# An eighth of a matrix checked in another stage, and blocks put before other tiles

**Trace summary.** How to read it: one execution, slowest core, us unless ns; L and a number is a source line. 1 busy time by engine, 2 the same in 40 slices (tenths; PEclk the granted TensorE clock), 3 DMA queues, 4 the chain that set the end, 5 groups by cost and what they waited for, 6 DMA issues and landing times. The chain is left out here.

```text
span 1448.9 us, 27640 instructions
## 1 busy us (share of the span) xinstructions
PE 1245.5 (86%) x8473; PEld 879.1 (61%) x8473; DVE 1213.3 (84%) x2351; ACT 606.4 (42%) x963; POOL 508.7 (35%) x273
## 2 busy tenths in 40 slices
PE   6399989999799999989999987679779888977664
PEld 3288878888578888878877765423334234333222
DVE  6989979995888888867765556799999999999996
ACT  6555544554111111122221346446726745673432
POOL 0000000000652222212110000188867867786882
PEclk8699999999999999999998998889999999999898
DMA  8379998997678888767766657478978887897992
GB/s 268 109 279 357 352 347 299 355 348 266 213 268 295 294 289 295 262 214 264 259 219 205 204 189 234 154 251 278 311 241 266 296 267 239 287 304 232 285 308 77
DMA packets 99964, 379.58 MB, mean 262 GB/s; under 512 B 11948, under 2 KB 25014, under 8 KB 91702
## 3 DMA queue, kind: packets, MB, share of 16 engines
q1 hardware_dynamic: 95720, 376.72, 76.9%
q10 hardware_dynamic: 4176, 2.10, 0.5%
HBM read 342.56 MB, written 36.21 MB: 261 GB/s over the span
## 5 line engine op out<-in xcount | busy, mean ns | idle before, releaser
L614 POOL TENSOR_TENSOR s2T<-feat,adjt 128x1024 f32<-128x1024 f32 x128 | 386.8, 3023 | 283.8 <-DVE feat L637 159.1
L658 DVE TENSOR_TENSOR_SCAN y<-PS,state,s2T 128x1024 f32<-128x1024 f32 x128 | 299.7, 2342 | 10.1 <-ACT PS L539 9.7
L446 PE MATMUL PS<-mT,idf 128*128 128x512 f32 x350 | 171.9, 621 | 53.7 <-DVE mT L651 53.7
L539 ACT ACTIVATE PS<-y2b,Aneg 128x1024 f32<-128x1024 f32 (+1 forms) x128 | 141.9, 1115 | 157.3 <-DVE y L658 156.1
L1682 DVE SCALAR_TENSOR_TENSOR adjt<-adjt 128x1024 f32<-128x1024 f32 (+1 forms) x96 | 157.7, 1642 | 18.0 <-DVE room L1693 13.6
L1408 ACT ACTIVATE rstd<-mv,sc 128x1 f32<-128x1 f32 x96 | 28.3, 295 | 325.0 <-DVE mv L1688 325.0
L1196 PE MATMUL PS<-y,s1T 128*128 128x262 f16 x1024 | 136.7, 282 | 29.2 <-DVE y L1550 23.0
L446 PEld LDWEIGHTS PS<-mT,idf 128*128 128x128 f32 x350 | 64.3, 196 | 157.4 <-DVE mT L651 93.2
L1393 ACT ACTIVATE mT<-PS 128x1024 fp8e4<-128x1024 bf16 x128 | 124.3, 1024 | 24.4 <-PE PS L1182 24.0
L1302 POOL TENSOR_TENSOR feat<-feat,k 128x1024 f32<-128x1024 f32 x4 | 7.7, 1918 | 348.6 <-DVEq L1674 348.6
L1196 PEld LDWEIGHTS PS<-y,s1T 128*128 128x128 fp8e4 x1024 | 98.5, 100 | 45.0 <-issue 29.7
(11 more groups left out here) (241 smaller groups left out, 1855.5 us busy)
## 6 DMA issues: line engine op xcount, KB each, us to landing
adjt<-scratch_bc SPq DMA_DIRECT2D x256, 512.0 KB, 5.0
adjt<-in_adj_dram SPq DMA_DIRECT2D x32, 2048.0 KB, 10.4
adjt<-in_adj_dram SPq DMA_DIRECT2D x32, 1024.0 KB, 5.2
mT<-scratch_mT SPq DMA_DIRECT2D x64, 512.0 KB, 4.6
adjt<-in_adj_dram SPq DMA_DIRECT2D x64, 512.0 KB, 4.7
scratch_mT<-mT SPq DMA_DIRECT2D x32, 512.0 KB, 10.6
scratch_s1T<-s1T SPq DMA_DIRECT2D x32, 512.0 KB, 9.2
s1T<-scratch_s1T SPq DMA_DIRECT2D x32, 512.0 KB, 3.7
```

What stands on the lines that cost most here:

```text
L446: ins = p.matmul(PS[:, sums_at(h) + b, :], idf[:], hC[i % NHC][:, b * BANK:(b + 1) * BANK], start=False, stop=(n == DS - 1))
L539: s.activation(decay(i), half(dt4, a, h), ACT.Exp, scale=Aneg[:, h, n:n + 1]).then_inc(S["m_dA"], 1)
L614: g.tensor_tensor(dBu[:, i % 2, :], half(dtu4, a, h), BC[:, i % NB, 0, :], ALU.mult).then_inc(S["m_dBu"], 1)
L658: v.tensor_tensor_scan(hh[:, i % 4, :], decay(i), dBu[:, i % 2, :], state[:, i:i + 1], ALU.mult, ALU.add).then_inc(S["m_h"], 1)
```

**Starting point.**

- median of 3 runs: 1450.39 us (1449.64 to 1451.01)
- the profiled execution: 1450.82 us, its span 1448.9 us
- granted TensorE clock, mean: 0.951 of full
- TensorE busy: 1245.5 us (86%)
- VectorE busy: 1213.3 us (84%)
- ScalarE busy: 606.4 us (42%)
- GpSimd busy: 508.7 us (35%)
- the checks, 96 in three stages: 157.7 us of VectorE

**Task.**

```
x = _layernorm(x + _L0_gnn_ref(x, h0, a, temp, adj, 1))      # attention over adj > 0, applied twice
x = _layernorm(x + _L1_gnn_ref(x, adj, weight, bias))        # d[:,None] * (adj + I) * d[None,:] @ (x @ W) + b
x = _layernorm(x + _L2_gnn_ref(x, adj, gcn_w, ...))          # relu(adj @ x @ W + b), layer norm, Mamba scan
x = _layernorm(x + _L3_gnn_ref(x, adj, W, B))                # weights(adj) @ (x @ W + B)
```

**Patch.** The checked columns of the fourth stage become 3072 to 3583. Columns 3584 to 4095 are checked in the first stage, from the tile that is there already, at the start of VectorE's step; the next load into that buffer waits for this check too. In step 0 the compare goes behind the masks and the low parts, and the low parts of the first operand go between the two masks. In the fourth stage ScalarE's blocks stand before tiles 11, 15, 17, 19, 21 and 23 and not 11, 14, 17, 19, 20, 21 and 22, and VectorE's blocks one tile later.

```diff
-        CHECK = {"b": (0, N // 2), "c": (N // 2, 3 * N // 4), "d": (3 * N // 4, N)}
+        CHECK = {"b": (0, N // 2), "c": (N // 2, 3 * N // 4), "d": (3 * N // 4, 7 * N // 8)}
+        rest = slice(CHECK["d"][1], N)
+        unused = y1b[:, NT - 4:NT, :].rearrange("p t d -> p (t d)").bitcast(F32)
...
-        ACT_D = {11: [0, 1], 14: [2, 3], 17: [4], 19: [5, 6], 20: [7, 8], 21: [9, 10], 22: [11, 12]}
-        DVE_D = {24: [0], 25: [1], 26: [2], 27: [3]}
+        ACT_D = {11: [0, 1], 15: [2, 3], 17: [4], 19: [5, 6], 21: [7, 8, 9, 10], 23: [11, 12]}
+        DVE_D = {25: [0], 26: [1], 27: [2], 28: [3]}
...
                     q.wait_ge(S["a_adjT"], 4 * (it + 1))
+                    q.wait_ge(S["a_chk"], it + 1)
                     q.dma_start(adjt[:, par, :], adj_rows[it + 2]).then_inc(S[f"adj{par}"], 16)
...
-            def firstlow():
-                for k, y in ((0, y1), (1, y2)):
-                    for t in range(NT):
+            def firstlow(k, y):
+                for t in range(NT):
...
                 g = k // 4
+                if static is None or static < NT:
+                    v.wait_ge(S[f"adj{par}"], (it - par) * 8 + 16)
+                    a = adjt[:, par, rest]
+                    if static is None or static >= 1:
+                        v.wait_ge(S["a_chk"], it)
+                    passed(v)
+                    v.scalar_tensor_tensor(out=unused, in0=a, scalar=0.0, in1=a, op0=ALU.is_gt, op1=ALU.not_equal, accum_out=cnt[:, 0, bass.ds(it, 1)]).then_inc(S["a_chk"], 1)
...
-                if static is None or static < NT - 4:
+                def over_next():
...
+                if static is None or 0 < static < NT - 4:
+                    over_next()
...
                     v.tensor_tensor(blocks(s1w, par), blocks(mw, par), overw[g][:, :, q * 32:(q + 1) * 32], ALU.bitwise_and).then_inc(S["a_s1"], 1)
+                    if static == 0:
+                        firstlow(0, y1)
                     v.wait_ge(S["a_s1"], it + 1)
                     v.tensor_tensor(s2w[:, par, :], mw[:, par, :], s1w[:, par, :], ALU.bitwise_xor).then_inc(S["a_s2"], 1)
-                if static == 0:
-                    firstlow()
+                    if static == 0:
+                        firstlow(1, y2)
+                        over_next()
```

More of the change, by code:

```diff
@@ L136, in build @@
         Es2 = sb("Es2", [P, 2, NT], F32)
-        cnt = sb("cnt", [P, 3, NT], F32)
+        cnt = sb("cnt", [P, 4, NT], F32)
         deg = sb("deg", [P, NT], F32)
@@ L214, in build @@
             "v_chain", "t_chain", "a_chain", "g_chain", "p_w",
-            "adj0", "adj1", "a_c", "a_s1", "a_adjT", "a_adjE", "a_s2", "a_prod", "a_ta", "a_tail", "a_feat", "a_low", "a_spl", "a_stS0", "a_stS1", "a_stM0", "a_stM1",
+            "adj0", "adj1", "a_c", "a_chk", "a_s1", "a_adjT", "a_adjE", "a_s2", "a_prod", "a_ta", "a_tail", "a_feat", "a_low", "a_spl", "a_stS0", "a_stS1", "a_stM0", "a_stM1",
             "b_ldS0", "b_ldS1", "b_ldM0", "b_ldM1", "b_h0", "b_h1", "b_s2", "b_chk", "chk_adj0", "chk_adj1", "b_prod", "z_ta", "z_var", "z_std", "b_x1", "b_xTp", "b_xTe", "b_y", "b_hi", "b_tail", "b_low", "b_cp", "b_q", "b_own", "b_hs",
@@ L1078, in entries @@
                     q.wait_ge(S["a_adjT"], 4 * NT)
+                    q.wait_ge(S["a_chk"], NT)
                 else:
@@ L1543, in _ @@
             ch.end(); ch.close()
-            def firstlow():
-                for k, y in ((0, y1), (1, y2)):
-                    for t in range(NT):
-                        v.wait_ge(S["s_init"], k * NT + t + 1)
-                        v.scalar_tensor_tensor(out=y[:, t, COLS:COLS + D], in0=xs[:, t, :], scalar=Es[:, k, t:t + 1], in1=y[:, t, 0:D], op0=ALU.mult, op1=ALU.subtract).then_inc(S["s_y0"], 1)
+            def firstlow(k, y):
+                for t in range(NT):
+                    v.wait_ge(S["s_init"], k * NT + t + 1)
+                    v.scalar_tensor_tensor(out=y[:, t, COLS:COLS + D], in0=xs[:, t, :], scalar=Es[:, k, t:t + 1], in1=y[:, t, 0:D], op0=ALU.mult, op1=ALU.subtract).then_inc(S["s_y0"], 1)
             ct = Chain(v, S["g_chain"])
@@ L1681, in check @@
                 a = adjt[:, par, PLACE[st]:PLACE[st] + hi - lo]
-                v.scalar_tensor_tensor(out=a, in0=a, scalar=0.0, in1=a, op0=ALU.is_gt, op1=ALU.not_equal, accum_out=cnt[:, "bcd".index(st), bass.ds(it, 1)]).then_inc(S[st + "_chk"], 1)
+                v.scalar_tensor_tensor(out=a, in0=a, scalar=0.0, in1=a, op0=ALU.is_gt, op1=ALU.not_equal, accum_out=cnt[:, "abcd".index(st), bass.ds(it, 1)]).then_inc(S[st + "_chk"], 1)
             def norm(st, z, dst, par, inc, meanwhile=None):
```

**Estimate beforehand.** The prediction took TensorE as the first stage's limit, VectorE once the check is added, and VectorE without slack in the fourth stage's last dozen or so tiles; 1450.4 + 9 - 11 = about 1448 us, range 1438 to 1459.

**After the run.** Change in run time: +0.79%.

The changed kernel takes 1461.38 us (1459.91 to 1463.15), the kernel before 1450.70 us in the same runs: a ratio of 1.0079 with a 95% interval of 1.0061 to 1.0096, about 11 us slower. The profiled execution took 1459.91 us with a span of 1458.1 us; its granted clock was 0.953 after 0.951.

The account below looks back on a forecast made before the run.

Parts of the forecast that it names:

- VectorE has about 0.4 us of slack a tile, so 30 tiles lose 0.3 us each, 9 us: First stage: the added check, 0.7 us with waits, exceeds VectorE's 0.4 us slack; 30 tiles lose about 0.3 us each, +9 us.
- No slack at all, about 1460 us: First stage, strongest opposing case: the whole 0.7 us lands on 31 tiles, +21 us against -11; no separate chance given.
- The shorter check in the fourth stage gives 7 us: Fourth stage: check about 0.6 us shorter, on the path in the last twelve or so tiles and a few first, -7 us.
- The vanished table loads give 4 us more, and the moved blocks cost nothing net: Fourth stage, loop behind tile 23: load pairs, 2 x 1.28 us for two tiles, go, perhaps -4 us; moved blocks net nothing.
- Low parts first count nothing: First stage's start: first product starts some 4 us earlier, but the next mask follows the same work and two checks; nothing counted.
- the sum 9 - 7 - 4 = -2: Whole kernel: first stage +9 us, fourth stage's check about -7 us and its table loads perhaps -4 us.

**Why the prediction was wrong.**

The main cause of the measured slowdown: in the first stage, from tile 4 to tile 27, VectorE was already the engine that sets the pace, so the new check of 512 entries lands there in full. Those 23 tiles took 226.66 us after 214.82, 11.8 us more, while the whole kernel lost 10.7 us. With the check cut to 16 columns and every wait left in place the same stretch took 215.62 us and the kernel 1450.11 us, beside 1447.82 us for the kernel before.

The prediction was 1448 us, slightly faster, with a range up to 1459 us; it missed on both. Step by step:

- *VectorE has about 0.4 us of slack a tile, so 30 tiles lose 0.3 us each, 9 us.* This step failed. Two tiles took 18.51 us before, while the last tiles, which have no compare and in which VectorE waits, took 9.06 a tile: 18.12 for two. VectorE was the limit by 0.4 us in two tiles. The slack was an average over the wrong stretch (25 tiles in its window, taken for 27): of 11.4 us of waits for the turned tile between 120 and 360 us, 9.7 us lay in the last four tiles, where no compare is left to do; in tiles 4 to 27 they were five times the fixed 0.42 us in front of a mask. What was measured is 0.58 us a tile at a steady pace ((19.67 - 18.51) / 2), against 0.61 us that the check holds the engine; over 23 tiles that makes 13.3 us, of which 1.6 us were won back where the loop starts over. The busy share misled as well: VectorE at 46.44 us of 50 looked as if it had 7% free, but the idle part was mostly fixed gaps ahead of single operations. TensorE's 50 us of 50 didn't make it the limit, as the ends of its matmuls are modelled: with two checks of 16 columns added two tiles took 18.70 us instead of 18.51, which TensorE's own work doesn't explain.
- *No slack at all, about 1460 us*: this was named as the strongest way to the other side, with 21 us lost and 11 won back. Its mechanism was right; its loss was too large by some 9 us, since VectorE sets the pace in 23 tiles and not in 31 and each lost 0.51 us on average and not 0.7, and its gain was too large by 4. That its time came out near the measured one is luck in part: it also took 2.9 us in the third stage and 2.2 us up to tile 4, of which it knew nothing.
- *The shorter check in the fourth stage gives 7 us.* Right within a microsecond: shortened alone, with nothing added in the first stage, it made the kernel 6.1 us faster (1441.88 us beside 1447.93, ratio 0.9954, 0.9936 to 0.9971).
- *The vanished table loads give 4 us more, and the moved blocks cost nothing net.* This step failed too. The loads vanished as forecast, 14 became 4. Beside the long check they stood in the shadow of VectorE: with the blocks moved alone the kernel took 1449.80 us beside 1447.82, and the four tiles with one of VectorE's blocks took the same 6.0 to 9.7 us with and without them. It was not the check alone that hid them: of the pair near 930 us the second load, 930.96 to 932.24 us, starts after VectorE's check has ended at 930.84, and is over 0.49 us before VectorE delivers what ScalarE works on next. With the check shortened alone the loads did come into the open, but VectorE waited only 0.75 and 0.67 us behind them, in two tiles: 1.4 us and not 4. And the moved blocks have a price: one that came a tile later made TensorE wait 2.6 us for its output in the changed kernel. With the check moved and the first step in its old order, the kernel took 1461.02 us with the new blocks and 1458.26 us with the old.
- *Low parts first count nothing.* Held: with the first step in its old order the changed kernel took 1461.02 us beside 1461.38. The first mask came 2.9 us earlier than before the change, and the second 0.7 us later.
- *Nothing was forecast for the third stage*, which lost 2.9 us. The gap at the head of its loop grew from 0.55 to 0.78 us. Every kernel with the first stage's check in it lost this much, none of the others did, and the count's address was ruled out. The Trainium skill, Runtime: NRT & Kernel Launch, section Instruction fetch mechanics, says that a taken branch whose target lies outside the two pages of instructions held at hand waits until the target's page is fetched. That would fit a gap at a loop's head in a program that became longer, but no run here shows the fetch, and the cause stays open.

So the sum 9 - 7 - 4 = -2 should have read about 11.8 + 2.9 - 6.9 = 7.8 in the profiles; with 2.2 us in the first tiles, 0.8 in the second stage and 1.8 won back in the last four tiles of the first, this gives the 9 us by which the scan starts later. These are sums over one profile of each kernel, and the fourth stage with the short check took 173.0 to 180.6 us in five of them.

**What to carry to other kernels.**

Before work is moved into an engine's idle time, read its waits tile by tile over the very stretch that takes the work: a wait that comes back with the same length before the same operation can be a cost and no slack (here 19 times 0.41 us before the change, and still 23 times 0.38 us with the check added), and an average that includes the stage's last tiles borrows slack from where it can't be used. The plain test is the pace: if it is longer than the other engine's own work for a tile, here 18.51 against 18.12 us, the engine you want to load may be the limit already. The Trainium skill, Perfetto Trace Analysis, section Optimization Strategy, says to look for gaps within the timestamps of the regime of interest; this case agrees, since 9.7 us of the 11.4 us of waits lay in the last four tiles, another regime. A long operation taken off an engine that isn't the limit, such as ten table loads, is worth little until the limit has moved: 12.9 us of loads less made nothing faster.

**What was not expected of the hardware.**

Two checks of 16 columns, each with 0.10 us from its start to its accumulator read, made two tiles 0.19 us slower: where an engine sets the pace, even so small an operation can be read off it. The same loop of the third stage, with the same list of instructions, took 8.07 us for two tiles in one program and 8.29 us in another that was longer ahead of it. In the fourth stage the same product took 3.66 us at a granted clock of 1.00, and 6.51 us in a profile in which TensorE had waited 5.30 us ahead of it and 0.50 was granted; VectorE's wait behind it made 2.6 of the 4.5 us between two profiles with the same work in that stage.
